# Issuing the larger transfer of the weights from ScalarE's queue instead of SyncE's

### Which function is being tuned?

```python
def _multihot_emb(idx_int, W):                 # genre 25, director 2186, actors 8030 columns, 2048 rows
    x = idx_int.astype(jnp.float32)
    emb = jnp.einsum('bv,ev->be', x, W)
    return emb / jnp.sum(x, axis=1, keepdims=True)
rate_emb = emb_rate[rate_idx]
genre_emb = _multihot_emb(genre_idx, W_genre)
director_emb = _multihot_emb(director_idx, W_director)
actors_emb = _multihot_emb(actors_idx, W_actor)
feats = jnp.concatenate((rate_emb, genre_emb, director_emb, actors_emb), axis=1)
return jnp.einsum('bf,ef->be', feats, W_lin) + b_lin
```

### Which lines change?

The second transfer of the weights is issued by ScalarE, as its first instruction, where SyncE issued it as its third. Sizes, destinations and semaphores are the same. SyncE's two other transfers stay in their order.

```diff
         first_cols = W_FIRST * P
+        w_flat = w32[:, :, :].rearrange("p s v -> p (s v)")

         @block.sync
         def _(sp):
             sp.sem_inc(wide_free, 1)
-            w_flat = w32[:, :, :].rearrange("p s v -> p (s v)")
             sp.dma_start(w_flat[:, 0:first_cols], w_pairs[:, 0:first_cols]).then_inc(w_landed[0], 16)
             sp.dma_start(small_raw[:, :], small).then_inc(small_landed, 16)
-            sp.dma_start(w_flat[:, first_cols:], w_pairs[:, first_cols:]).then_inc(w_landed[1], 16)
...
         @block.scalar
         def _(act):
+            nc.scalar.dma_start(w_flat[:, first_cols:], w_pairs[:, first_cols:]).then_inc(w_landed[1], 16)
+
             act.wait_ge(small_landed, 16)
```

### What does the profiler show before the change?

One profiled execution on the slowest core, in us unless ns is written; L12 is line 12 of the kernel. 1 busy time (PEld: TensorE's weight loads), 2 busy tenths in 40 slices (PEclk: granted clock), 3 DMA queues, 4 the chain that ended last, 5 costly groups with the idle time before them and its releaser, 6 DMA issues. The chain is left out here.

```text
span 209.6 us, 3520 instructions
## 1 busy us (share of the span) xinstructions
PE 157.7 (75%) x1484; PEld 141.6 (68%) x1484; DVE 138.5 (66%) x198; ACT 20.4 (10%) x38; POOL 13.2 (6%) x29
## 2 busy tenths in 40 slices
PE   0795595799999394987949195864939587599973
PEld 0485594699999383876939185754938477499972
DVE  2611189999999591937649192765829285599994
ACT  2060287200000000000000000000000000000043
POOL 6000000000110101010010101010110500000000
PEclk9996589699999878596999979997996969789999
DMA  7999999999999999999999999999999898999991
GB/s 209 275 288 263 247 203 231 207 210 224 207 230 207 230 203 234 195 242 195 231 203 234 199 219 219 215 224 207 231 199 238 191 246 191 209 215 207 212 239 35
DMA packets 4070, 45.42 MB, mean 217 GB/s; under 512 B 608, under 2 KB 992, under 8 KB 1888
## 3 DMA queue, kind: packets, MB, share of 16 engines
q0 software_dynamic: 3344, 41.95, 94.2%
q1 hardware_dynamic: 720, 3.39, 4.3%
HBM read 86.76 MB, written 0.52 MB: 416 GB/s over the span
## 5 line engine op out<-in xcount | busy, mean ns | idle before, releaser
L402 DVE TENSOR_TENSOR seen<-seen,ring 128x2560 uint32<-128x2560 uint32 x30 | 84.7, 2822 | 43.6 <-DMA ring<-x_stream 43.1
L489 PE MATMUL acts<-w_parts,ring 128*128 128x193 bf16 x1008 | 94.6, 255 | 1.8 <-SPq L200 1.7
L489 PEld LDWEIGHTS acts<-w_parts,ring 128*128 128x128 bf16 x1008 | 90.8, 101 | 3.5 <-SPq L200 2.3
L489 PE MATMUL dirgen<-w_parts,ring 128*128 128x193 bf16 (+1 forms) x304 | 41.1, 292 | 36.9 <-DMA ring<-x_stream 20.2
L489 PEld LDWEIGHTS dirgen<-w_parts,ring 128*128 128x128 bf16 (+1 forms) x304 | 31.1, 113 | 45.9 <-DMA ring<-x_stream 21.2
L291 ACT ACTIVATE junk<-ring,minus_one 128x1536 bf16<-128x1536 uint16 (+1 forms) x2 | 2.3, 1148 | 163.1 <-DMA ring<-x_stream 163.1
L226 POOL DMA_DIRECT2D ring<-x_stream x14 | 7.6, 546 | 132.0 <-DVE seen L402 84.9
L519 PE MATMUL acts<-lin_block,w 128*128 128x128 f32 x26 | 5.2, 352 | 4.5 <-DMA w<-w_pairs 4.5
L364 DVE TENSOR_REDUCE sums_dg<-dirgen 128x128 f32<-128x384 f32 x16 | 8.6, 537 | 0.0
L351 DVE TENSOR_TENSOR w_rest<-acts,w_parts 128x512 f32<-128x512 f32 (+1 forms) x4 | 2.4, 592 | 9.1 <-ACT w_parts L278 8.8
L519 PEld LDWEIGHTS acts<-lin_block,w 128*128 128x128 f32 x26 | 4.7, 264 | 4.7 <-DMA w<-w_pairs 4.7
(11 more groups left out here) (58 smaller groups left out, 69.5 us busy)
## 6 DMA issues: line engine op xcount, KB each, us to landing
ring<-x_stream POOLq DMA_DIRECT2D x14, 2560.0 KB, 38.6
ring<-x_stream POOLq DMA_DIRECT2D x2, 1280.0 KB, 38.0
w<-w_pairs SPq DMA_DIRECT2D x1, 2048.0 KB, 21.3
ring<-x_stream POOLq DMA_DIRECT2D x2, 640.0 KB, 34.8
ring<-x_stream POOLq DMA_DIRECT2D x2, 384.0 KB, 35.7
w<-w_pairs SPq DMA_DIRECT2D x1, 576.0 KB, 3.7
out<-out_sb SPq DMA_DIRECT2D x1, 480.0 KB, 6.0
ring<-x_stream POOLq DMA_DIRECT2D x1, 256.0 KB, 37.6
```

The lines of the kernel that those rows point to most:

```text
L402: nc.vector.tensor_tensor(seen[:, :], seen[:, :], ring[:, n % RING, :].bitcast(U32), ALU.bitwise_or).then_inc(checked, 1)
L489: return nc.tensor.matmul(region[:, t, 0:MOVING], entries, w_parts[rows, slot, 0:MOVING], start=start, stop=False, skip_group_check=True)
```

### What were the times without the change?

| what | value |
|---|---|
| median of 3 runs | 211.52 us |
| the profiled execution: its time, its span | 211.41 us, 209.6 us |
| TensorE matmul busy | 157.7 us (75%) |
| VectorE busy | 138.5 us (66%) |
| ScalarE busy | 20.4 us (10%) |
| DMA moved | 45.42 MB, 217 GB/s on average |
| chain that ended last | DMA 38% of the span, TensorE 4%, VectorE 2% |

### What did the forecast say?

The prediction took the kernel to be bound by the transfers, the x stream's queue holding the DMA engines for 94.2% of the span. It forecast 211.5 - 0.4 = 211.1 us, range 209.5 to 213.2.

### Did it help?

Run time went up by 4.9%.

The changed kernel took 221.82 us (median, 221.79 to 222.8) against 211.54 us (211.39 to 212.15): a ratio of 1.0492, 95% interval 1.0478 to 1.0506, so 10.3 us slower. The profiled execution took 222.8 us, its span is 221.0 us; it is the longest of the six, and 11.4 us longer than the profiled execution before. Where the executions of a kernel fall into two groups, the faster group alone is compared.

The account below looks back on a forecast made before the run.

Parts of the forecast that it names:

- the forecast gain of 0.4 us: At the start: idle DMA time of 0.65 us plus up to 0.9 us of earlier start, of which 0.4 us is won.
- the delay of the constants: At the start: the constants land later than 5.03 us, sharing the engines with the large weights; no size given.
- the likeliest case: Whole kernel: time within 0.5% of before, chance 0.55; predicted 211.1 us.
- the slack: Before the x stream's queue runs dry: 4.5 us in the wait for the large weights and another 10 to 12.
- The strongest way to the other side: Constants land at about 25 us, first block some 15 us later, fifth load after queue ran dry: about 215 us.

### Why was the prediction wrong?

The main cause of the loss: the constants, 172.5 KB that every later step waits for, landed at 29.1 us instead of 4.95 us, because the transfer of the larger weights ran beside the two transfers of SyncE's queue instead of behind them. With all three transfers on SyncE's queue and the constants merely put last, and so with neither a new queue nor late smaller weights, the kernel took 221.98 us, as long as with the change (221.82 us). With the larger weights on ScalarE's queue but issued once the constants had landed, it took 211.71 us, and with the constants ahead of them on ScalarE's queue 211.89 us.

- That the kernel is bound by the transfers of the x stream was right, and it is why the loss stayed: from the landing of the fifth block of the stream to the end it is 140.1 us before and 140.6 us after, so the gap was not made up. In the changed kernel the DMA share is 0.01 to 0.07 from 57 to 66 us, against 1.02 before.
- That the larger weights land earlier, and that TensorE's wait for them is not on the path that sets the end, was right. They took 17.2 us instead of 21.3, the wait of 4.5 us vanished, and the fourth block of the stream landed only about 0.2 us earlier. With the larger weights issued behind the constants' landing TensorE waited 6.2 us for them, and the kernel took 211.71 us all the same. Of the forecast gain of 0.4 us that is a half, and it was buried.
- The step that failed was the delay of the constants. The prediction said that they land later because they share the engines, gave no size for it in the likeliest case, and took it as within the slack. It was 24.1 us. The trace of before held the hint: the 2,048 KB of weights, alone in their queue beside the stream, needed until 23.0 us (issued at 1.72 us, 21.3 us to landing) and landed together with the stream's first block, at 22.9 us (1.25 + 21.6). The trace's records of single packets show what differed. When the stream's first packet started, at 4.4 us, all 128 rows of the smaller weights and 58 of the 128 rows of the constants had started in the kernel before. In the changed kernel, with the larger weights beside them, the stream's first packet started at 5.6 us, and by then only 46 rows of the smaller weights had started and none of the constants.
- Why so long: in the pages of the profile each of these transfers is 144 packets, the larger weights for 2.10 MB and SyncE's four (smaller weights, constants, two of the output) 576 together; in the records 128 of a transfer are rows and 16 are of 4 bytes. On 16 engines that is 9 packets an engine, however few bytes they hold.
- The packet records show the queues taking turns, packet by packet. A row of the stream (20,480 bytes) took 1.53 us, one of the larger weights 0.61, one of the smaller weights 0.19 and one of the constants 0.07. While all three queues were busy, the smaller weights' packets came 2.30 us apart on an engine (1.53 + 0.61 + 0.19 = 2.33), nearly all of it the others' time. With the constants ahead of the smaller weights the first place in the queue took 15.7 us, against 18.6 us with three times the bytes in it. Between the smaller weights' landing at 19.4 us and their own at 29.1 us the constants had only the stream beside them: their 144 packets alternated with 144 of the stream, 96 of them of 1.53 us and 48 short ones of 256 or 4 bytes between the first block and the second, so 6 long turns of 1.60 us on each engine, 9.6 us against the 9.7 us measured. The Trainium skill, "DMA: Bandwidth & Descriptors", section "Queues, rings and completion order", states that each DMA engine goes round the queues and takes a whole packet from one before it turns to the next; the 96 and 48 packets of the stream against the constants' 144 agree with it.
- The slack was mis-sized. The prediction saw about 12 us between the fifth block's load and the end of the queued work, and 4.5 us more in the wait for the larger weights. A load that follows another landed 11.6 us behind it (71.3 less 59.7), but one issued with nothing ahead of it needed 15.6 us from its issue. So, to land at 71.3 us, it had to be issued 4 us before the fourth block landed, by about 55.7 us, and the slack behind 46.8 us was 8.9 us. With the 4.5 us of the wait that is 13.4 us, where the prediction counted 14.5 to 16.5; against a delay of 24.1 us neither is enough.
- With that the loss adds up. From the constants' landing to the fifth load is 37.4 us of work before TensorE's wait is added (46.84 - 4.95 - 4.52), and 37.5 us in the changed kernel (66.59 - 29.05). The load is thus issued 10.9 us after 55.7, it lands 10.9 us later than before, and the time grew by 10.3 us. With the constants first and the smaller weights at 27.05 us the load was issued at 58.24 us, 2.5 us too late, and landed 2.7 us later; there the smaller weights held TensorE up, so what counts is the last of the transfers that it needs first. TensorE's clock doesn't explain the loss: its granted clock was 0.50 (1.2 GHz) from 57 to 63 us in the changed kernel, after TensorE had stood idle for 3.8 us, but the work from the constants' landing to the load took 37.5 us against 37.4.
- The strongest way to the other side was the right mechanism, named with too small a chance and a size too small: it had the constants at about 25 us and the time at 215 us. By the sum above, 25 + 37.4 is 62.4, 6.7 us too late, and the time would have been about 218 us. It left out the 4 us of a load with nothing ahead of it, and had the constants 20 us late and the first block's work 15 us, where they came 24.1 us and 19.3 us late.

### What carries over to other kernels?

A transfer that others wait for should be through before a long stream begins to move, or stand at the head of a queue of its own with nothing large beside it: in a queue beside busy ones each of its packets here waited for one of theirs, 1.53 us beside the stream, however few bytes its own held. With the DMA engines full, a second issuing engine moves a large transfer forward by pushing back what shares them, so ask first which of the transfers has someone waiting. And when a bound stream is fed by buffers that come free, compute the last moment at which the next load may be issued, with the time of a load that has nothing ahead of it; waits in front of that moment were free here (with the larger weights issued behind the constants' landing the load came 1.9 us later, and the kernel took 211.71 us), those behind it were paid nearly in full.

### What was not expected of the hardware?

- 172.5 KB in 128 rows took 27.8 us from issue to landing in the second place of a queue beside two busy ones, and 3.7 us in the same place when the larger weights came behind them. Put first beside the same two queues they still took 15.7 us, more than four times the 3.7 us that 576 KB took in first place before the change.
- Size hardly set the landing of two transfers that ran side by side: 2,048 KB on ScalarE's queue and 576 KB on SyncE's, both issued at about 0.8 us, landed 17.2 and 18.6 us later. The Trainium skill, "DMA: Bandwidth & Descriptors", section "Issuing engines are not separate DMA queues", states that transfers issued by several engines run on the same 16 DMA engines and interleave, and that only issue time is saved by it; here the issue taken off SyncE lasted 0.43 us, and the fourth block of the stream landed 0.2 us earlier.
- A load of 2,560 KB needed 15.4 to 15.8 us from its issue in the three runs in which the queue had run dry or nearly so. Behind another one it landed 11.6 us after that one in the kernel before, and 12.3 us in the changed kernel (74.06 + 20.4 less 82.2).
